# Sparse attention in a two-layer network: unscaled probabilities, transposed by products with diagonals that hold gate over sum

## The diff under test

Exponentials now go straight to bf16 tiles (`P`, `Pc`, `Pw`), unscaled. `dve_scale` becomes `dve_diag`: it writes three 128x128 diagonals (identity times 1/sum times gate), and the transposes become matmuls of the probabilities with these diagonals as the moving operand, into f32; the two tiles of the window are added there by two more products. A batch of transposes holds 4 tiles, not 8. TensorE also sums the compressed scores over the four heads (a fifth block of 128 columns), and VectorE reads that sum in one operation. The window's scores move behind the products with the values. Line numbers in the hunks are those of before and after.

```diff
-        self.P = [at(f"sP{k}", [128, 17 * 128], BF16, R + 40960 + 4352 * k)
+        self.P = [at(f"sP{k}", [128, 2048], BF16, R + 40960 + 4096 * k)
...
-        self.PT = [at(f"pT{k}", [128, 1024], BF16, R + 57344 + 2048 * k)
-                   for k in range(3)]
+        self.PT = [at(f"pT{k}", [128, 512], BF16, R + 57344 + 1024 * k)
+                   for k in range(6)]
...
-        self.Pc = [at(f"pc{k}", [128, 512], F32, T + 1024 + 2048 * k)
+        self.Pc = [at(f"pc{k}", [128, 512], BF16, T + 1024 + 1024 * k)
                    for k in range(2)]
+        self.Pw = [at(f"pw{k}", [128, 1024], BF16, T + 3072 + 2048 * k)
+                   for k in range(2)]
+
+        self.dg = [[at(f"dg{k}_{b}", [128, 128], BF16,
+                       (R + 49152, T + 7680, R + 56832)[b] + 256 * k)
+                    for b in range(3)] for k in range(2)]
...
-        return (self.n_tiles(h) + 7) // 8
+        return (self.n_tiles(h) + 3) // 4
@@ -581,11 +586,15 @@
         t.matmul(self.psS[:, sl:sl + 512], self.idb[:, :],
                  self.cmask[:, tau * 128:(tau + 1) * 128].unsqueeze(1)
                  .to_broadcast([128, G, 128]), start=True, stop=False)
+
+        t.matmul(self.psS[:, sl + 512:sl + 640], self.idb[:, :],
+                 self.cmask[:, tau * 128:(tau + 1) * 128], start=True, stop=False)
         for g in range(G):
-            mm = t.matmul(self.psS[:, sl + g * 128:sl + (g + 1) * 128],
-                          self.qb[kvh % 2][:, g * TOK + tau * 128:
-                                           g * TOK + (tau + 1) * 128],
-                          self.ckT[:, kvh * 128:(kvh + 1) * 128],
+            q = self.qb[kvh % 2][:, g * TOK + tau * 128:g * TOK + (tau + 1) * 128]
+            ck = self.ckT[:, kvh * 128:(kvh + 1) * 128]
+            t.matmul(self.psS[:, sl + g * 128:sl + (g + 1) * 128], q, ck,
+                     start=False, stop=(g == G - 1))
+            mm = t.matmul(self.psS[:, sl + 512:sl + 640], q, ck,
                           start=False, stop=(g == G - 1))
         mm.then_inc(self.s_sc, 1)
@@ -635,16 +644,30 @@
     def pe_ptr(self, t, h, b):
+
+
+
+
+        u, g = divmod(h, 4)
         n = self.tb0[h] + b
+        nt = self.n_tiles(h)
+        dg, P = self.dg[h % 2], self.P[h % 2]
         if b == 0:
             t.wait_ge(self.s_p, h + 1)
         if n >= 2:
             t.wait_ge(self.s_te, n - 1)
-        bank = self.bk[4 + n % 2][:, :].bitcast(BF16)
-        for k in range(8 * b, min(8 * b + 8, self.n_tiles(h))):
-            ins = t.transpose(bank[:, (k % 8) * 128:(k % 8 + 1) * 128],
-                              self.P[h % 2][:, k * 128:(k + 1) * 128],
-                              self.idb[:, :])
+        for k in range(4 * b, min(4 * b + 4, nt)):
+            out = self.bk[4 + n % 2][:, (k % 4) * 128:(k % 4 + 1) * 128]
+            if k == 0:
+                ins = t.matmul(out, self.Pc[u % 2][:, g * 128:(g + 1) * 128],
+                               dg[0][:, :], start=True, stop=True)
+                continue
+            ins = t.matmul(out, P[:, (k - 1) * 128:k * 128], dg[1][:, :],
+                           start=True, stop=(k < nt - 2))
+            if k >= nt - 2:
+                o = g * 256 + (k - nt + 2) * 128
+                ins = t.matmul(out, self.Pw[u % 2][:, o:o + 128], dg[2][:, :],
+                               start=False, stop=True)
         ins.then_inc(self.s_tb, 1)
     def pe_pv(self, t, h, b):
@@ -655,13 +678,13 @@
         t.wait_ge(self.s_te, n + 1)
         if g == 0 and b == 0 and u >= 1:
             t.wait_ge(self.s_cb, u)
-        for k in range(8 * b, min(8 * b + 8, nt)):
+        for k in range(4 * b, min(4 * b + 4, nt)):
             if k == 0:
                 lhs = self.cv[:, kvh * 128:(kvh + 1) * 128]
             else:
                 lhs = self.V[kvh % 2][:, (k - 1) * 128:k * 128]
             mm = t.matmul(self.bk[6][:, g * 128:(g + 1) * 128], lhs,
-                          self.PT[n % 3][:, (k % 8) * 128:(k % 8 + 1) * 128],
+                          self.PT[n % 6][:, (k % 4) * 128:(k % 4 + 1) * 128],
                           start=(k == 0), stop=(k == nt - 1))
         mm.then_inc(self.s_pv, 1)
@@ -740,23 +763,17 @@
                 self.pe_comp(t, u + 1)
             if h + 1 < NH:
                 self.pe_fine(t, h + 1)
+            nb = self.n_batch(h - 1) if h >= 1 else 0
+            for b in range(min(2, nb)):
+                self.pe_ptr(t, h - 1, b)
+            if fill[1]:
+                self.pe_q(t, qg, fill[0], fill[1])
+            for b in range(nb):
+                self.pe_pv(t, h - 1, b)
+                if b + 2 < nb:
+                    self.pe_ptr(t, h - 1, b + 2)
             if g == 3 and u + 1 < NU:
                 self.pe_window(t, u + 1)
-            if h >= 1:
-                nb = self.n_batch(h - 1)
-                self.pe_ptr(t, h - 1, 0)
-                if nb > 1:
-                    self.pe_ptr(t, h - 1, 1)
-            if fill[1]:
-                self.pe_q(t, qg, fill[0], fill[1])
-            if h >= 1:
-                self.pe_pv(t, h - 1, 0)
-                if nb > 2:
-                    self.pe_ptr(t, h - 1, 2)
-                if nb > 1:
-                    self.pe_pv(t, h - 1, 1)
-                if nb > 2:
-                    self.pe_pv(t, h - 1, 2)
     def act_vst(self, s, pg):
@@ -796,12 +813,13 @@
         s.wait_ge(self.s_ca, u + 1)
         if u >= 2:
             s.wait_ge(self.s_p, 4 * (u - 1))
+            s.wait_ge(self.s_tb, self.tb0[4 * (u - 1)])
         for g in range(G):
             s.activation(self.Pc[par][:, g * 128:(g + 1) * 128],
                          self.cs[:, g * 128:(g + 1) * 128], ACT.Exp, scale=-1.0,
                          bias=self.cmin[:, g:g + 1],
                          accum_out=self.sums[par][:, 3 * g:3 * g + 1])
-        s.activation(self.e[:, :], self.imp[:, :], ACT.Exp, scale=-0.25,
+        s.activation(self.e[:, :], self.imp[:, :], ACT.Exp, scale=-1.0,
                      bias=self.r1[:, 0:1], accum_out=self.rr[:, 0:1]
                      ).then_inc(self.s_ce, 1)
@@ -813,7 +831,9 @@
         k = h % 2
         c = 0 if tau < 4 else 1
         s.wait_ge(self.s_tt, h + 1)
-        s.activation(self.S[k][:, 0:KT], self.S[k][:, 0:KT], ACT.Exp, scale=-1.0,
+        if h >= 2:
+            s.wait_ge(self.s_tb, self.tb0[h - 1])
+        s.activation(self.P[k][:, 0:KT], self.S[k][:, 0:KT], ACT.Exp, scale=-1.0,
                      bias=self.fmin[k][:, c:c + 1],
                      accum_out=self.sums[par][:, 3 * g + 1:3 * g + 2]
@@ -821,9 +841,12 @@
     def act_window(self, s, u):
         par = u % 2
         s.wait_ge(self.s_wm, u + 1)
+        if u >= 2:
+            s.wait_ge(self.s_tb, self.tb0[4 * (u - 1)])
         for g in range(G):
-            w = self.Ssl[:, g * 256:(g + 1) * 256]
-            s.activation(w, w, ACT.Exp, scale=-1.0, bias=self.wmin[:, g:g + 1],
+            c = slice(g * 256, (g + 1) * 256)
+            s.activation(self.Pw[par][:, c], self.Ssl[:, c], ACT.Exp, scale=-1.0,
+                         bias=self.wmin[:, g:g + 1],
                          accum_out=self.sums[par][:, 3 * g + 2:3 * g + 3]
                          ).then_inc(self.s_we, 1)
@@ -841,12 +864,11 @@
     def act_ptr(self, s, h):
         for b in range(self.n_batch(h)):
             n = self.tb0[h] + b
-            nk = min(8, self.n_tiles(h) - 8 * b)
+            nk = min(4, self.n_tiles(h) - 4 * b)
             s.wait_ge(self.s_tb, n + 1)
-            if n >= 3:
-                s.wait_ge(self.s_pv, n - 2)
-            s.copy(self.PT[n % 3][:, 0:nk * 128],
-                   self.bk[4 + n % 2][:, :].bitcast(BF16)[:, 0:nk * 128]
+            if n >= 6:
+                s.wait_ge(self.s_pv, n - 5)
+            s.copy(self.PT[n % 6][:, 0:nk * 128], self.bk[4 + n % 2][:, 0:nk * 128]
                    ).then_inc(self.s_te, 1)
@@ -941,20 +963,15 @@
         if u >= 1:
             v.wait_ge(self.s_ce, u)
         for g in range(G):
-            ins = v.tensor_scalar(
+            v.tensor_scalar(
                 self.cs[:, g * 128:(g + 1) * 128],
                 self.psS[:, sl + g * 128:sl + (g + 1) * 128], -SCALE, BIG,
                 op0=ALU.mult, op1=ALU.min, accum_out=self.cmin[:, g:g + 1])
-        ins.then_inc(self.s_sl, 1)
-        v.drain()
-        v.tensor_reduce(
-            self.imp[:, 0:127],
-            self.cs[:, :].rearrange("p (g b) -> p b g", g=G)[:, 0:127, :],
-            axis=AX, op=ALU.add)
-        v.drain()
-        v.tensor_reduce(self.r1[:, 0:1], self.imp[:, :], axis=AX, op=ALU.min)
-        v.drain()
-        v.tensor_scalar(self.r1[:, 0:1], self.r1[:, 0:1], 0.25, None, op0=ALU.mult)
+
+        v.tensor_scalar(
+            self.imp[:, 0:127], self.psS[:, sl + 512:sl + 639], -0.25 * SCALE, 1000.0,
+            op0=ALU.mult, op1=ALU.min, accum_out=self.r1[:, 0:1]
+            ).then_inc(self.s_sl, 1)
         v.drain().then_inc(self.s_ca, 1)
@@ -1017,34 +1034,21 @@
         ins.then_inc(self.s_sl, 1)
```

(32 more changed lines are left out.)

## What the kernel has to compute

```python
csim = einsum(qg, ck) * scale                 # compressed keys: 127 blocks + 1 memory row
c_out = softmax(where(cmask, csim, NEG)) @ cv
imp = csim[..., 1:].mean(axis=2)              # mean over the 4 heads of a group
imp = softmax(concat([-1000, imp]))[..., 1:]
sel_val, sel_idx = top_k(imp, 4)              # 4 blocks of 16 keys for each token, and its own
f_out = softmax(where(fmask, rq @ fk.T * scale, NEG)) @ fv
s_out = softmax(where(band, rq @ sk.T * scale, NEG)) @ sv      # window of 64
gates = sigmoid(hidden @ w_gate.T + b_gate)
out = gates[0] * c_out + gates[1] * f_out + gates[2] * s_out
x = layernorm(x + out @ w_o.T)
```

## The kernel as it stood

| what | value |
|---|---|
| time, median of 3 | 5749.85 us (5740.73 to 5945.71) |
| profiled execution | 5760.27 us, span of its slowest core 5758.7 us |
| spans of the 8 cores in it | 5706.7 to 5758.7 us |
| busy share of the span: TensorE, VectorE, ScalarE | 83%, 49%, 29% |
| chain that ended last: TensorE, VectorE, queue of VectorE, DMA, ScalarE | 58%, 14%, 9%, 10%, 2% |
| ScalarE moving transposes out (L848) | x448, 327.2 us, 767 ns each |
| projections of queries on TensorE (L567) | x2048, 525.5 us, 412 ns each |

### One profiled run, no edit

The page is one execution under the profiler, slowest core; times in us unless marked ns, Lnnn a source line. Parts: engine busy times, 40 slices in busy tenths (PEclk is TensorE's granted clock), DMA queues, the critical chain, the costliest instruction groups (busy, mean ns, idle before and its releaser), DMA issues.

```text
span 5758.7 us, 75060 instructions; the slowest of 8 cores (5706.7 to 5758.7 us)
## 1 busy us (share of the span) xinstructions
PE 4757.1 (83%) x25288; PEld 2268.8 (39%) x25288; DVE 2804.5 (49%) x6079; ACT 1683.1 (29%) x3219; POOL 147.6 (3%) x281
## 2 busy tenths in 40 slices
PE   4999996767767767656999999999964999699995
PEld 1444443433434434433444444444422444233332
DVE  0104317777777877874223144443264655444442
ACT  0110014555555555553001111111132111333333
POOL 0000000000000000000000000000000000000000
PEclk8999997888888888868999999999986999899997
DMA  9343441111111011113768677778478578535456
GB/s 153 57 70 71 86 70 28 28 28 28 34 20 35 19 36 28 28 57 79 152 148 212 133 179 179 179 177 97 87 206 192 120 158 179 142 77 112 92 119 197
DMA packets 184501, 589.25 MB, mean 102 GB/s; under 512 B 50880, under 2 KB 69952, under 8 KB 143040
## 3 DMA queue, kind: packets, MB, share of 16 engines
q0 software_dynamic: 39888, 272.68, 28.3%
q1 hardware_dynamic: 143088, 309.67, 18.0%
q10 hardware_dynamic: 1152, 2.10, 0.1%
HBM read 759.53 MB, written 97.52 MB: 149 GB/s over the span
## 4 chain that ended last, share of the span: by engine, by line
PE 58%; DVE 14%; DMA 10%; DVEq 9%; issue 5%; ACT 2%; another core or an unknown queue 1%; SPq 0%; ACTq 0%; POOL 0%; POOLq 0%
PE ps L1543 18%; PE ps L1610 10%; PE ps L499 8%; PE ps L1641 5%; PE ps L534 4%; DMA vbias<-b 3%; PE ps L567 3%; DMA res<-y 3%; DVEq L1001 2%; DVE sS L1002 2%; DVEq L1044 2%; PE ps L1587 2%; DVE sP L1045 2%; DMA bmc<-bm_scr 1%; DMA y_out<-yb 1%
## 5 line engine op out<-in xcount | busy, mean ns | idle before, releaser
L1543 PE MATMUL ps<-wr,xT 128*128 128x512 bf16 x6144 | 1408.5, 386 | 33.1 <-DMA wr<-w 21.5
L1543 PEld LDWEIGHTS ps<-wr,xT 128*128 128x128 bf16 x6144 | 606.3, 99 | 754.4 <-issue 83.7
L1610 PE MATMUL ps<-pfm,wr 128*128 128x512 bf16 x2752 | 596.5, 379 | 0.8 <-ACT pfm L1775 0.8
L567 PE MATMUL ps<-xall,fr 128*128 128x512 bf16 x2048 | 525.5, 412 | 0.0
L499 PE MATMUL ps<-xall,fr 128*128 128x512 bf16 x2048 | 465.1, 389 | 72.4 <-DMA xall<-xt 37.2
L848 ACT COPY pT<-ps 128x1024 bf16<-128x1024 bf16 (+2 forms) x448 | 327.2, 767 | 460.3 <-PE ps L645 459.4
L1610 PEld LDWEIGHTS ps<-pfm,wr 128*128 128x128 bf16 x2752 | 268.4, 98 | 322.1 <-issue 1.3
L645 PE MATMUL ps<-idb,sP 128*128 128x128 bf16 x2560 | 230.7, 246 | 170.6 <-DVEq L1048 170.5
L1953 DVE SCALAR_TENSOR_TENSOR act<-ps,b1s,sg 128x512 bf16<-128x512 f32 x172 | 128.9, 750 | 448.0 <-PE ps L1610 339.1
L1842 DVE TENSOR_TENSOR wr<-wr,ps 128x512 bf16<-128x512 bf16 x256 | 175.3, 685 | 351.8 <-PE ps L1498 349.2
L816 ACT ACTIVATE sS<-sS,fmin 128x256 f32<-128x256 f32 (+7 forms) x256 | 321.1, 1254 | 82.9 <-DVEq L1006 81.5
(11 more groups left out here) (166 smaller groups left out, 5148.7 us busy)
## 6 DMA issues: line engine op xcount, KB each, us to landing
wr<-w POOLq DMA_DIRECT2D x96, 1024.0 KB, 20.0
msk<-maskT SPq DMA_DIRECT2D x32, 2048.0 KB, 10.4
wr<-v POOLq DMA_DIRECT2D x51, 1024.0 KB, 8.2
y<-yst SPq DMA_DIRECT2D x144, 256.0 KB, 2.4
yb<-y SPq DMA_DIRECT2D x24, 1536.0 KB, 8.7
fr<-wq POOLq DMA_DIRECT2D x32, 1024.0 KB, 8.3
res<-y SPq DMA_DIRECT2D x128, 256.0 KB, 3.4
wr<-u POOLq DMA_DIRECT2D x20, 896.0 KB, 7.2
```

Source lines behind the costliest of these rows:

```text
L567: mm = t.matmul(self.q_bank(qg)[:, :], self.front_piece(w)[:, kc * 128:(kc + 1) * 128], self.x_own(kc, half * 512, half * 512 + 512), star ...
L1543: mm = t.matmul(ps[:, :], self.xT[kc // 16][:, o:o + 128], self.ring[w % 8][:, kl * 512:(kl + 1) * 512], start=(kc == 0), stop=(kc == KC - 1))
L1610: mm = t.matmul(self.bk[2 * (h % 2) + gu][:, :], self.ring[w % 8][:, o:o + 128], self.pfm[:, rc * TOK + th * 512: rc * TOK + (th + 1) * 51 ...
```

## Measured

Faster: a run takes 2.7% less time than it did.

The changed kernel is faster: its time is 0.9727 of the time before (95% interval 0.9677 to 0.9776), about 157 us of 5750. The medians of all runs, 5813.09 us after and 5799.47 us before, say otherwise only because they hold executions in which one die ran at a lower clock; the ratio leaves these out, and what follows is read from core 7, whose die was undisturbed in both profiles (span 5706.7 us before, 5542.8 us after).

A forecast was written before the change was run, and what follows sets the result against it. The prediction took VectorE to bound the attention loop, with TensorE the bound after the change. 370 us of waits gone, less 75 us of added products, made 295 us saved: 5455 us, range 5360 to 5570.

The forecast's parts named there:

- added products: On TensorE, two window products a head and five a unit for the head sum, 90 ns each: 75 us added.
- VectorE's load is the bound, and TensorE waits for it: Attention loop: VectorE busiest at 78% against TensorE's 71%; TensorE waits for it 1.71 us a head, 438 us in all.
- I take 85% of the waits as gone: Attention loop: of TensorE's 438 us of waits for VectorE, 370 us were to vanish.
- TensorE the bound at 5.3 us a head: Attention loop: TensorE's 5.0 us a head plus 0.29 us of added products becomes the limit.
- VectorE at 4.6 us a head or less: VectorE's load falls from 5.5 us: 1.77 us a head goes, at most 0.84 us returns as diagonals.
- small operations: VectorE's minor work that also goes, left unpriced beside the 1.77 us a head.
- ScalarE makes more and smaller moves, but has room: ScalarE, busy 57% of a stretch, takes the extra moves; no time was counted for them.
- the way to fail: Waits only change releaser, VectorE to ScalarE, whose moves follow exponentials; period stays, added products give 5825 us; slower: chance 0.03.
- a higher clock: A denser TensorE may be granted a clock above 0.86; nothing was counted for it.

## Looking back

### Why the forecast was right in direction and main mechanism, and almost twice too large

The cause of the gain is that VectorE has less to do for each head. Its busy time in the attention loop fell from 1386 to 1047 us, and the kernel from 1 to 0.9727 of its time. With operations of the old sizes put back on VectorE (368 us in the loop), and everything else of the change kept, the kernel took 1.0199 of the time before where they stood ahead of a head's diagonals and 1.0152 where they stood behind. So it is VectorE's work in all, in program order, and not the path from one head's exponential to its transposes. The two other parts add nothing that the times resolve: with the window's scores put back in their old place the kernel took 0.9737, with the head sum put back on VectorE 0.9704, and the window's move alone gave 0.9971. In the trace the window's old place made the loop 36 us longer, so up to that much of the 162 us may be its share.

The forecast was 5455 us, 295 us less (range 5360 to 5570); the kernel came to 0.9727 of before, some 157 us less, and to 5583 and 5593 us in the two executions that this ratio counts, 13 and 23 us above the range. Term by term, in the loop of core 7:

| term | forecast, us | measured, us |
|---|---|---|
| TensorE's waits for VectorE | -370 (85% of 438) | -266 (436 to 170) |
| TensorE's waits for ScalarE | 0 | +97 (109 to 206) |
| busy time of TensorE, at like clock | +75 (added products) | +108 to +144 (1228 to 1337 and 1373 us) |
| TensorE's clock | 0 | -102 to -138 (1337 and 1373 to 1235 us busy) |
| sum in the loop | -295 | -162 (idle time -169, busy time +6) |

The 1337 and 1373 us are TensorE's busy time in the two runs with VectorE's work put back, at mean clocks of 0.86 and 0.84 (0.85 before).

- **"VectorE's load is the bound, and TensorE waits for it": right.** Putting the load back is what shows it.
- **The step that failed: "I take 85% of the waits as gone", with TensorE the bound at 5.3 us a head.** 266 of 436 us went, 61%. The forecast compared busy times, each a mean over the heads: with VectorE at 4.6 us a head or less, below TensorE, its waits should all but vanish. VectorE's load did fall, and further than that, from 5.4 to 4.1 us a head (1386 and 1047 us over 256): a diagonal cost 310 ns, not 280 at most, but the scaling of the window (353 ns) and a product with the gates (163 ns), which the sum left among small operations, went too. TensorE still waits 170 us for it, and a head takes 6.3 us. The trace shows why the means mislead: VectorE's work is not spread evenly over the four heads of a unit. One unit of the changed kernel, core 7, each stretch from a head's first product with the values to the next head's (length, then busy us and count of PE, PEld, DVE, ACT and POOL, then clock, DMA share and GB/s):

```profile
1558.12:1562.83 4.71, 4.38 (x36) 2.54 (x35) 1.93 (x10) 4.06 (x15) 0.00 (x0) 1.00 0.02 5
1562.83:1567.76 4.93, 2.91 (x28) 1.73 (x27) 4.02 (x10) 3.82 (x8) 0.00 (x0) 1.00 0.00 0
1567.76:1577.41 9.65, 7.48 (x44) 3.70 (x44) 8.00 (x27) 5.08 (x14) 0.00 (x0) 0.82 0.00 1
1577.41:1584.28 6.87, 5.87 (x47) 3.23 (x46) 3.92 (x19) 3.28 (x6) 0.00 (x0) 1.00 0.07 21
```

Over 63 units the third stretch takes 9.25 us on average, with VectorE busy for 6.96 us of it, 2.0 us of that with the window's scores; the other three take 4.90 to 6.18 us with VectorE busy for 2.25 to 4.06. 104 of the 170 us of TensorE's waits for VectorE end in the third, and during 134 of the 170 us VectorE was at work. So it was mostly late with work of its own, which the mean over a head hides. That is a reading of the trace; no run spread this work over the heads.

- **"ScalarE makes more and smaller moves, but has room": the room is no answer.** ScalarE was busy for 1049 of 1617 us and stood idle 271 us ahead of its moves; TensorE's waits for it rose by 97 us all the same. A batch is now 4 tiles, so a head has 3 hand-overs TensorE to ScalarE to TensorE where it had 1.75, each with a move of 512 ns in it; during some 50 of the 206 us ScalarE was at an exponential. With the moves cut from 512 to 231 ns these waits fell from 206 to 129 us and the kernel to 0.9633. The forecast named this as the way to fail and priced it at all or nothing; it came to 97 us.
- **TensorE's busy time was mis-sized, 108 to 144 us for 75, and the clock paid for it.** With VectorE's load back, TensorE ran as many instructions as in the changed kernel, at mean granted clocks of 0.86 and 0.84, and was busy 1337 and 1373 us; in the changed kernel 1235 us at 0.93; before, with 809 fewer, 1228 us at 0.85. Such a mean lies between its two levels, 1.2 and 2.4 GHz. The added products by themselves do not account for it: with the 310 of the head sum left out TensorE was busy 16 us less at the same clock, 51 ns a product where the forecast took 90. The window's move alone added 29 us at the same clock of 0.85; what the smaller batches add was not separated. The forecast counted nothing for a higher clock, and said so; by this count (an estimate) the gain without it would have been some 25 to 60 us (162 less 138 or 102). That the forecast came within a factor of two is in part luck: its other terms were further off, and this one, which it left out, made up for them.

The Trainium skill, "TensorE: Matmul & The Clock Gate", part 4 (PE-mode transpose), says that transposes do not count as work for the clock as other products do. By it, products in the place of transposes would lift the clock by themselves. The runs do not show that: with the products in place and VectorE's load back the loop's clock was 0.86 and 0.84, with transposes 0.85. It rose to 0.93 only when TensorE's idle time fell from 551 to 383 us. The same page of the Trainium skill, section "What's actually happening", has the clock follow how busy the engine was of late. The runs agree in the main, but the idle time of the loop as a whole does not settle the clock: with the window's scores put back it was 387 us at 0.90.

Left open: whether the rest of the waits for VectorE would go if its work of a unit were spread over the four heads. Of other orders only the window's old place was run, and there TensorE waited 194 us for VectorE.

### What to carry to other kernels

Where three engines hand work round in a loop, the waits for the busiest one shrink when its work does, but here not to nothing once its mean busy time was below another's: look at its load stretch by stretch, since work that comes once in four heads can fall into one of them, and price the hand-overs too, each with the operation inside it. Judge a wait by what happens when it is moved: a wait of 182 us ahead of the window's scores could be moved away for at most 0.6% of the time, because most of it turned up elsewhere. And when an engine with a clock that follows its work gets fewer waits and more work, look at its clock before adding the work to the bill.

### What the runs showed of the hardware

- Three operations of VectorE on 128 columns: a diagonal (bf16 to bf16, two scalars from memory) took 310 ns, the old f32 to bf16 scaling with one such scalar 280 ns, an f32 to f32 scaling by a constant 227 ns. So bf16 at both ends did not make the diagonal cheaper than the others; what its second scalar costs was not separated.
- The same TensorE program, 9610 instructions in the loop, was busy for 1235, 1337 and 1373 us at mean granted clocks of 0.93, 0.86 and 0.84; nothing but VectorE's work differed.
- VectorE's idle time swallowed most of 80 us of work that came once in four heads (8 us on the loop, and 24 us on TensorE's idle time, with 310 products fewer on TensorE), but not 368 us that came with every head (264 to 270 us on the loop).
